# S4D taps moved from the delta-rule stage to the projection stage; delta output accumulated in one PSUM bank

**Profile.** How to read it: one execution, slowest core, us unless ns; L and a number is a source line. 1 busy time by engine, 2 the same in 40 slices (tenths; PEclk the granted TensorE clock), 3 DMA queues, 4 the chain that set the end, 5 groups by cost and what they waited for, 6 DMA issues and landing times. The chain is left out here.

```text
span 2135.4 us, 30320 instructions
## 1 busy us (share of the span) xinstructions
PE 1704.9 (80%) x9645; PEld 1315.8 (62%) x9646; DVE 1504.9 (70%) x4457; ACT 761.2 (36%) x1433; POOL 439.0 (21%) x334
## 2 busy tenths in 40 slices
PE   5988733899989938888546699999998755899997
PEld 3666632898988923554424465556655555799996
DVE  6666587888888737897566898888986324366565
ACT  4434394232333224443213134533443320233232
POOL 1221201443444200000000132131321200222221
PEclk8767655777877858777667799999999865899998
DMA  7623354111211131110030000000000050666652
GB/s 178 168 86 97 89 176 155 41 42 41 61 41 41 27 116 40 31 39 20 10 112 3 2 1 11 12 2 10 11 10 10 10 172 0 228 189 200 200 188 60
DMA packets 188407, 156.44 MB, mean 73 GB/s; under 512 B 109873, under 2 KB 165364, under 8 KB 186906
## 3 DMA queue, kind: packets, MB, share of 16 engines
q1 hardware_dynamic: 180762, 133.27, 21.2%
q0 software_dynamic: 7552, 22.03, 3.5%
HBM read 123.28 MB, written 41.42 MB: 77 GB/s over the span
## 5 line engine op out<-in xcount | busy, mean ns | idle before, releaser
L2266 ACT ACTIVATE expert_hT<-expert_h_bank,expert_b1s 128x128 f32<-128x128 f32 x320 | 91.1, 368 | 192.1 <-PE expert_h_bank L2238 192.1
L2238 PE MATMUL expert_h_bank<-expert_xT,expert_w1s 128*128 128x128 f32 x1280 | 152.2, 278 | 0.0
L2238 PEld LDWEIGHTS expert_h_bank<-expert_xT,expert_w1s 128*128 128x128 f32 x1280 | 148.4, 194 | 0.6
L2250 PE MATMUL expert_o_bank<-cross_w_all,expert_hT 128*128 x640 | 144.6, 379 | 0.0
L1796 POOL TENSOR_TENSOR dec_fo<-dec_fo,keep_x_all 128x1024 f32<-128x1024 f32 x8 | 21.6, 2699 | 554.0 <-ACT dec_fo L1692 554.0
L2250 PEld LDWEIGHTS expert_o_bank<-cross_w_all,expert_hT 128*128 128x128 f32 x640 | 118.6, 190 | 14.5
L1563 PE MATMUL dec_r_bank<-dec_xfT,dec_w 128*128 128x512 f32 x256 | 113.9, 603 | 6.6 <-ACT dec_xfT L1705 6.6
L1586 PE MATMUL dec_o_bank<-dec_w,dec_hid 128*128 128x256 f32 x512 | 111.9, 379 | 0.8 <-ACT dec_hid L1711 0.8
L348 DVE SCALAR_TENSOR_TENSOR qkv_conv<-qkv_pre,qkv_taps,qkv_conv 128x512 f32<-128x512 f32 x144 | 96.4, 743 | 15.0 <-ACT qkv_conv L307 14.9
L1586 PEld LDWEIGHTS dec_o_bank<-dec_w,dec_hid 128*128 128x128 f32 x512 | 97.2, 190 | 14.8 <-ACT dec_hid L1711 1.6
L250 PE MATMUL qkv_mm_bank<-qkv_xt,qkv_w 128*128 128x512 f32 x192 | 95.2, 656 | 12.9 <-DMA qkv_xt<-in_x_T 11.6
(11 more groups left out here) (446 smaller groups left out, 4235.9 us busy)
## 6 DMA issues: line engine op xcount, KB each, us to landing
expert_w1s<-in_L_ffn_W SPq DMA_DIRECT2D x40, 1024.0 KB, 5.6
toeplitz<-in_fir_pad SPq DMA_DIRECT2D x8, 1024.0 KB, 13.5
qk_T<-qkv_act POOLq DMA_DIRECT2D x32, 256.0 KB, 5.3
long_toep<-toeplitz SPq DMA_DIRECT2D x8, 1024.0 KB, 4.8
delta_kq<-qk_T SPq DMA_DIRECT2D x32, 256.0 KB, 3.3
cross_w_all<-in_L_ffn_W SPq DMA_DIRECT2D x8, 1024.0 KB, 10.7
expert_b2s<-in_L_ffn_b SPq DMA_DIRECT2D x40, 128.0 KB, 2.9
qkv_xt<-in_x_T SPq DMA_DIRECT2D x8, 512.0 KB, 4.9
```

Of the source, the lines that this page charges most:

```text
L2238: mm = nc.tensor.matmul(hb[par][i][:, m * P:(m + 1) * P], w1s[:, slot, k, f:f + P], xT[:, par, k], start=(k == 0), stop=(k == KD - 1))
L2250: mm = nc.tensor.matmul(ob[par][:, 0:D], hT[:, par, k], w2f[:, bass.ds(e * (HT * D) + k * D, D)], start=(k == 0), stop=(k == HT - 1))
L2266: ins = nc.scalar.activation(hT[:, par, f], hb[par][i][:, m * P:(m + 1) * P], ACT.Gelu, bias=b1s[:, slot, f:f + 1])
```

**Timings so far.**

| | us |
|---|---|
| median of 3 runs | 2128.67 |
| the profiled execution, own time | 2137.17 |
| its span in the profile | 2135.4 |
| TensorE busy | 1704.9 (80%) |
| VectorE busy | 1504.9 (70%) |
| ScalarE busy | 761.2 (36%) |
| GpSimd busy | 439.0 (21%) |
| mean granted TensorE clock | 0.804 |

**Computes.**

```python
# attention: q, k, v = silu(causal_conv4(x @ W)); chunked delta rule over 4 heads of 64
q, k = l2norm(q), l2norm(k)
oi = qi @ S + attn @ u2                 # delta output of a chunk: state read plus chunk part
S  = S + k_i.T @ u2
# cross attention: taps of the S4D filter, 256 channels x 512 taps, from 64 complex states
dtA = exp(log_dt)[:, None] * (A_re + 1j * A_im)
dC  = (C_re + 1j * C_im) * (exp(dtA) - 1) / A
K   = 2 * einsum('dn,dnl->dl', dC, exp(dtA[:, :, None] * arange(512))).real
```

**Change tried.** The coefficients move, as they are, from the long-filter stage into the first round of the projection pipeline. The taps move from the delta stage into the projection pipeline, 32 channels for each of the 8 sequences instead of 16 for each of the 16 pairs, in single buffers laid over tiles that are unused at that time; the offset of the phases is added by ScalarE (Identity with a bias) instead of VectorE, and the 4 quarters of the taps are stored by 4 DMAs instead of being picked out by 4 copies. The store of k on GpSimd's queue becomes a step of its own behind the phases. In the delta stage the state read and the chunk part of the output accumulate in one PSUM bank per pair, and ScalarE writes them out with the scale rq, in 8 activations of 128x64.

```diff
-KG = 16
+KG = 32                                  # projection stage:
+                def taps(u, par, n):     # TensorE
+                    pe.wait_ge(cc_done, u + 1)
+                    pe.wait_ge(pre_done, min(u * 6 + 16, 6 * B) if isinstance(u, int) else u * 6 + 16)
+                    for g in range(KG // 4):
+                        mm = nc.tensor.matmul(bank[0][:, g * 4 * KI:(g + 1) * 4 * KI], pj[...], cc[...], start=True, stop=True)
+                    mm.then_inc(tap_done, 1)
-                pipeline(pe, B, [(2, turns), (0, products)])
+                pipeline(pe, B, [(2, turns), (0, products), (2, taps)])
+                def waves(u, par, n):    # ScalarE
+                    act_e.wait_ge(ph_done, u + 1)
+                    nc.scalar.activation(arg, arg, ACT.Exp).then_inc(ex_done, 1)
+                    nc.scalar.activation(ph[:, :, 0:KJ], ph[:, :, 0:KJ], ACT.Identity, bias=off[:, 0:1])
+                    nc.scalar.activation(ph[:, :, KJ:KJ + KI], ph[:, :, KJ:KJ + KI], ACT.Identity, bias=off[:, KJ:KJ + 1]).then_inc(ex_done, 1)
+                def sines(u, par, n):
+                    act_e.wait_ge(red_done, u + 1)
+                    nc.scalar.activation(ph, ph, ACT.Sin, scale=SIN).then_inc(sn_done, 1)
-                pipeline(act_e, B, [(1, silu), (2, copy_turned), (0, copy_out)])
+                pipeline(act_e, B, [(2, sines), (1, silu), (2, copy_turned), (0, copy_out), (2, copy_taps), (0, coefficients), (1, waves)])
+                def reduce(u, par, n):   # VectorE
+                    dve.wait_ge(ex_done, u * 2 + 2)
+                    ch = Chain(dve, g_step, u)
+                    ch(nc.vector.tensor_scalar(whole, ph, ROUND, ROUND, ALU.add, ALU.subtract))
+                    nc.vector.tensor_tensor(ph, ph, whole, ALU.subtract).then_inc(red_done, 1)
+                def powers(u, par, n):
+                    dve.wait_ge(sn_done, u + 1)
+                    at_least(dve, tap_done, u)
+                    TT(pj, arg[:, :, 0:KJ], ph[:, :, 0:KJ], ALU.mult)
+                    TT(arg[:, :, KJ:KL], arg[:, :, KJ:KL], ph[:, :, KJ:KL], ALU.mult).then_inc(pw_done, 1)
...
+                    TT(cc, cc, cb, ALU.add).then_inc(cc_done, 1)
-                pipeline(dve, B, [(2, copy_turned), (1, short), (0, convolve)])
+                pipeline(dve, B, [(2, reduce), (2, copy_turned), (1, short), (2, powers), (0, convolve), (0, coefficients)])
+                def phases(u, par, n):   # GpSimd
+                    pool.wait_ge(kern_done, 1)
+                    at_least(pool, cc_done, u)
+                    nc.gpsimd.tensor_tensor(arg, per_head(a[:, bass.ds(u * KG, KG)], KL), over_heads(lrow[:], KG), ALU.mult)
+                    nc.gpsimd.tensor_tensor(ph, per_head(w_[:, bass.ds(u * KG, KG)], KL), over_heads(lrow[:], KG), ALU.mult).then_inc(ph_done, 1)
-                pipeline(pool, B, [(1, squares)])
+                pipeline(pool, B, [(1, squares), (1, phases), (1, store_k)])
```

```diff
                                          # delta stage, TensorE:
-                            mm = MM(two_heads(Ob[e], 0)[:, h], kq[:, par, e, h], now[:, par, e, h], start=True, stop=True)
+                            mm = MM(two_heads(Ob[par], e)[:, h], kq[:, par, e, h], now[:, par, e, h], start=(e == 0 and h == 0), stop=False)
...
-                            mm = MM(half(Ob[e], 1)[:, h], att[:, par, e, h], z[:, e, h], start=True, stop=True)
+                            mm = MM(half(Ob[par], e)[:, h], att[:, par, e, h], z[:, e, h], start=False, stop=(e == 1 and h == NH - 1))
-                pipeline(pe, NP, [(2, recall), (1, join), (2, first), (2, taps), (1, turned), (2, second), (0, gram), (2, third), (2, finish), (0, gram_q)])
+                pipeline(pe, NP, [(2, recall), (1, join), (2, first), (1, turned), (2, second), (0, gram), (2, third), (2, finish), (0, gram_q)])
+                def output(w, par, n):   # ScalarE
+                    act.wait_ge(o_done, w + 1)
+                    for e in range(2):
+                        dst, src, r = tile_of(do_flat, w, e), half(Ob[par], e), scal(rq, w, e)
+                        for h in range(NH):
+                            ins = nc.scalar.activation(dst[:, h], src[:, h], ACT.Copy, scale=r[:, h:h + 1])
+                    ins.then_inc(o_out, 1)
-                pipeline(act, NP, [(1, waves), (2, recalled), (2, first), (2, taps), (1, sines), (2, second)])
+                pipeline(act, NP, [(2, first), (2, second), (2, output)])
-                        TT(tile_of(do_flat, w, e), half(Ob[e], 1), tile_of(do_flat, w, e), ALU.add).then_inc(o_step[e], 1)
-                        TT(tile_of(do_flat, w, e), tile_of(do_flat, w, e), per_head(scal(rq, w, e), HD), ALU.mult)
-                pipeline(dve, NP, [(1, join), (2, recall), (1, spread_join), (1, reduce), (1, turned), (2, second), (1, powers), (2, finish)])
+                pipeline(dve, NP, [(1, join), (2, recall), (1, spread_join), (1, turned), (2, second), (2, finish)])
```

More of the change, by code:

```diff
@@ L36 @@
 SIN = 6.2831850
+KG = 32
+KJ = 32
+KI = S // KJ
+KL = KJ + 2 * KI
 ROUND = 1.5 * 2.0 ** 23
@@ L170, in qkv_stage @@
         ab = sc.sb("ab", [P, 2, NC, NH, BLK])
+        ldt, Ar, Ai, Cr, Ci, a, w_, alpha, beta_k, lrow, off = [
+            keep["kernel_" + n] for n in ("ldt", "Ar", "Ai", "Cr", "Ci", "a", "w", "alpha", "beta", "lrow", "off")]
+        H = P // 2
+        room = keep["do_all"][:].rearrange("p t e -> p (t e)")
+        dt, th, em, e1, er, ei, t0, t1, t2, t3, sh, co = [room[:, i * D:(i + 1) * D] for i in range(12)]
+        arg, ph, whole = [room[:, i * KG * KL:(i + 1) * KG * KL].rearrange("p (g l) -> p g l", g=KG) for i in range(3)]
+        o = 3 * KG * KL
+        pj = room[:, o:o + KG * KJ].rearrange("p (g l) -> p g l", g=KG)
+        o += KG * KJ
+        cb, cc = [room[:, o + i * KG * KI:o + (i + 1) * KG * KI].rearrange("p (g l) -> p g l", g=KG) for i in range(2)]
+        tap = keep["fl_all"][:].rearrange("p t e -> p (t e)")[:, 0:KG * KI].rearrange("p (g c i) -> p g c i", c=4, i=KI)
         bank = [sc.ps(f"mm{i}") for i in range(3)]
@@ L199, in qkv_stage @@
         qk_out, k_out = keep["qk_out"], keep["k_out"]
+        kern_step, kern_act, kern_done = sc.sem("kernel_step"), sc.sem("kernel_act"), sc.sem("kernel_done")
+        ph_done, ex_done, sn_done, g_step, red_done = [sc.sem(n) for n in ("phase_done", "exp_done", "sin_done", "reduce_step", "reduced")]
+        pw_done, c_step, cc_done, tap_done, tap_ev, taps_out = [
+            sc.sem(n) for n in ("powers_done", "coeffs_step", "coeffs_done", "taps_done", "taps_copied", "taps_stored")]
         qk_dst = d["qk_T"].rearrange("(m p) (c b t) -> p m c b t", p=P, b=B, t=P)
@@ L223, in load, with store_taps @@
                             kernel_loads(sp, d, keep)
-                        toeplitz_rows(sp, d, keep, range(*[(0, 0), (0, 2), (2, 5), (5, FIR_PARTS)][u]))
+                        toeplitz_rows(sp, d, keep, range(*[(0, 0), (0, 2), (2, 5), (5, FIR_PARTS), (0, 0), (0, 0), (0, 0), (0, 0)][u]))
                 own_dst = d["blocks"].rearrange("(c b h q) i j -> (q i) c b h j", c=NC, b=B, h=NH)
+                taps_dst = d["taps"].rearrange("c l -> (c l)").rearrange("(u g c j i) -> c j u g i", g=KG // 4, c=4, j=KJ, i=KI)
+                def store_taps(u, par, n):
+                    sp.wait_ge(tap_ev, u + 1)
+                    for c in range(4):
+                        sp.dma_start(taps_dst[c][:, bass.ds(u, 1)].rearrange("j u g i -> j (u g) i"), tap[c * KJ:(c + 1) * KJ, :, c]).then_inc(taps_out, 16)
                 fs_dst = d["short"].rearrange("(c b p) e -> p c b e", b=B, p=P)
@@ L234, in store @@
                         sp.dma_start(own_dst[:, c, bass.ds(u, 1)].rearrange("p b h j -> p (b h) j"), ab[:, par, c]).then_inc(own_out[par], 16)
-                pipeline(sp, B, [(0, load), (2, store)])
+                pipeline(sp, B, [(0, load), (2, store), (3, store_taps)])
+                sp.wait_ge(taps_out, 16 * 4 * B)
                 for par in range(2):
@@ L246, in products @@
                     pe.wait_ge(x_in[par], n * 16 + 16)
+                    at_least(pe, tap_ev, u - 2)
                     for m in range(6):
@@ L292, in turns @@
                     mm.then_inc(own_done, 1)
-                pipeline(pe, B, [(2, turns), (0, products)])
+                def taps(u, par, n):
+                    pe.wait_ge(cc_done, u + 1)
+                    pe.wait_ge(pre_done, min(u * 6 + 16, 6 * B) if isinstance(u, int) else u * 6 + 16)
+                    for g in range(KG // 4):
+                        mm = nc.tensor.matmul(bank[0][:, g * 4 * KI:(g + 1) * 4 * KI], pj[:, 4 * g:4 * g + 4].rearrange("p c j -> p (c j)"),
+                                              cc[:, 4 * g:4 * g + 4].rearrange("p c i -> p (c i)"), start=True, stop=True)
+                    mm.then_inc(tap_done, 1)
+                pipeline(pe, B, [(2, turns), (0, products), (2, taps)])
             @block.scalar
@@ L328, in copy_turned, with coefficients, copy_taps @@
```

(169 more changed lines are left out.)

19 lines of the change are left out of this document (removed).

**Effect.** Run time went up by 4.3%.

The changed kernel takes 2220.02 us (median of 4 runs, 2216.4 to 2224.48) against 2125.99 us before: a ratio of 1.0426, 95% interval 1.0389 to 1.0464. The forecast was 2200 us, within 2095 to 2280. The profiled execution of the kernel before is one of its slower ones (2137.17 us), so the two profiles differ by 83 us where the medians differ by 94.

| stage, us | before | after | difference |
|---|---|---|---|
| projection, to VectorE's last work | 264.8 | 442.9 | +178.1 |
| long filter, to VectorE's first work in the delta stage | 104.3 | 99.7 | -4.6 |
| delta, to VectorE's first work in gating | 396.9 | 308.5 | -88.4 |
| all later stages | 1369.4 | 1367.7 | -1.7 |
| span | 2135.4 | 2218.8 | +83.4 |

A forecast was written before the change was run, and what follows sets the result against it. The prediction took a loop through VectorE and TensorE to bound the projection, and the two engines to limit each other in the delta stage. Its sum, +165 - 13 - 80, about +70 us, gave 2200 us, from 2095 to 2280.

The forecast's parts named there:

- The loop through VectorE, TensorE and ScalarE: Projection stage: no engine full, a loop through VectorE and TensorE sets the time; added work costs some 20 us per sequence.
- strongest case for a faster kernel: Projection loses only 70 us, TensorE takes 16.5 us per delta pair, 112 us less: about 2075 us; faster given 0.26.
- the reduction: Projection, VectorE's half of the loop: the phase reduction at 128x2048 takes 4.5 us per sequence.
- GpSimd beside the convolution: Projection: GpSimd's doubled phases run beside the convolution and stretch VectorE's work, adding 3.5 us per sequence.
- the work that ScalarE's order puts ahead of the copies: Projection: sine, table load and six SiLUs stand between convolution and head sums, about 7 us more per sequence.
- The powers: Projection, VectorE's half of the loop: the powers take 4.8 us per sequence.
- Fill and drain: Projection's ends: 17 us for the coefficients at the start and one later round to drain, within 165 us added.
- what the coefficients return: Long-filter stage: the coefficients leave its end, which saves 13 us.
- VectorE's lighter load: Delta stage: VectorE loses nearly half its work, so 16 pairs fall from 23.5 to about 18.5 us, 80 us.

**Why the prediction was right in direction and where its terms were off.**

The main cause of the slower time is the projection stage. Its round of one sequence grew from 31.1 to 51.8 us, because the new work of the taps lay on the path through VectorE, TensorE and ScalarE instead of in their waits. The stage grew by 178 us, while the delta stage gave back 88 and the long-filter stage 5. The prediction had this balance, 165 against 80 and 13, and came out 20 us low. By the profiles it had the projection 13 us too small, the return of the long-filter stage 8 too large and that of the delta stage 8 too small. The last two cancel by luck; the rest of the 20 us lies mostly between the profiles' difference, 83 us, and that of the medians, 94.

**The loop through VectorE, TensorE and ScalarE.** The prediction read the projection as a serial loop in which no engine is full and work added to either half counts in full, some 20 us per sequence. The runs bear this out: the round grew by 20.7. Moving ScalarE's sines behind the copies of the turned tiles alone brought the kernel from 2220 to 2174 us; cutting GpSimd's phase products to one channel alone (most of the taps' angles left out), to 2174.5; both, to 2132.9, with a round of 38.8. In the round the two edits add, 13.0 us, and the phase reduction and the products of the powers on VectorE, 8.3 us on the timeline, account for the rest. The prediction's strongest case for a faster kernel, that the new work mostly fits into VectorE's waits (2075 us, below its own range), does not hold: the reduction and the powers add to the round in full.

**The mis-sized term: GpSimd beside the convolution.** The prediction gave it 3.5 us per round, from how far GpSimd stretched VectorE's subtraction of the phases before: about what one such subtraction loses, at twice the size. It was 6.6: both GpSimd products of 4.1 us fall on the convolution, and each holds one of its steps, usually 0.74 us long, for up to 4.11. In their old place, the delta stage, the products held VectorE too, but less: the rounding and the subtraction of the phases lost some 28 us there over the whole stage, where the convolution and the short filter now lose some 44. Both are estimates: 16 roundings and 16 subtractions took 18.4 and 40.1 us where they need 0.69 and 1.23 each, and 13 steps now last 3.4 us longer than usual. Part of the old products ran beside instructions that read PSUM, which were not held (last section). Two other terms were forecast too large: the reduction at 4.5 where it took 3.5, and the work that ScalarE's order puts ahead of the copies at 7 where it took 5.8. The powers took 4.9 against 4.8. The round came out at the forecast because these errors cancelled, which is luck.

**Fill and drain.** From the first head sums to the last but one, six rounds, the profile shows 306.9 us against 185.8, 121 more. The start, up to the first head sums, cost 32 us more, 18.6 of them the coefficients. The end cost 25 more; 11.0 of them are VectorE's wait, ahead of the last sequence's reduction, for the phases and the exponential, with no other work left to cover it. That is 178 us in all, where the prediction had 165.

**The step that failed: what the coefficients return.** The prediction took the 13 us that they had held at the end of the long-filter stage as saved; the stage gave back 4.6. Before, the second store of the inverses was issued at 346.4 us and the next stage's first load followed at 361.0, after the coefficients; after, the store went out at 526.3 and the load followed at 533.9. So the coefficients had run beside the 7.6 us that pass behind the store in any case, and only 7 us of them were on the path. At the start of the stage 2 us were lost again: 17.0 us instead of 15.1 pass from VectorE's last work in the projection to its first on the inverses.

**The delta stage.** 80 us were forecast and 88 measured; over the middle of the stage TensorE rose from 91% to 98% busy and its granted clock from 0.80 to 0.92. The prediction named one cause, VectorE's lighter load. The runs show two parts that are worth more together than one by one. With taps and coefficients moved and the old output path kept, the delta stage took 355.6 us instead of 396.9, and the kernel 2267.7; accumulating the output in one bank took off 48 us more. The same output part on the old kernel gave 0.4% (ratio 0.9958, interval 0.9921 to 0.9996). With the taps still there VectorE was 80% busy and TensorE's clock stayed at 0.81. Of the 48 us some three fifths go with shorter matmuls, as the clock rose from 0.84 to 0.92, and two fifths with less idle time of TensorE. This is an estimate from two windows of 200 us: per matmul 128.7 ns busy and 9.1 idle with the old output path, 116.8 and 2.1 with the new. Whether the clock rose because the waits became shorter was not shown by a run of its own.

**To carry to other kernels.**

Idle time on every engine does not make a stage free to take more work. Moved work is free only where it fills a wait without making that wait end later: follow one round of the stage from engine to engine and see on which leg each new instruction, and each new position in an engine's order, falls. A step that waits late (here the sines) belongs behind the steps that are already able to run; that order alone was worth 46 us here. Two parts of one change can be worth more together than one by one, so time them apart and together before one is kept or dropped.

**What the runs showed of the hardware.**

A VectorE instruction with two SBUF inputs can be held for the whole of a GpSimd product: the convolution step's maximum is 4111 ns beside GpSimd products of 4.1 us, and 783 ns with those products cut. Instructions with one input in PSUM were not held. In the delta stage before the change VectorE adds a tile in PSUM to one in SBUF, and 24 of the 32 additions ran for more than half of their time beside a GpSimd product. By tile (min/median/max ns), this addition, then the rounding of one SBUF tile and the subtraction of two:

```profile
L957 DVE TENSOR_TENSOR delta_TTf<-delta_D_bank,delta_TTf x32: 680/691/692, 383.2 to 730.9; 128x512 f32<-128x512 f32 x32
```

```profile
L993 DVE TENSOR_SCALAR delta_whole<-delta_ph x16: 693/694/2275, 380.2 to 728.3; 128x1024 f32<-128x1024 f32 x16
L994 DVE TENSOR_TENSOR delta_ph<-delta_ph,delta_whole x16: 1226/2805/2806, 381.9 to 729.0; 128x1024 f32<-128x1024 f32 x16
```

One pair of chunks shows both cases. The subtraction is held beside the first GpSimd product, and two of the additions take their usual time beside the second:

```profile
562.49 2.37 POOL L923 TENSOR_TENSOR delta_arg<-kernel_a,kernel_lrow 128x1024 f32<-128x1024 f32 x1 [11.18 <-PE delta_G_bank L858]
564.83 2.88 POOL L925 TENSOR_TENSOR delta_ph<-kernel_w,kernel_lrow 128x1024 f32<-128x1024 f32 x1
```

```profile
563.14 2.81 DVE L994 TENSOR_TENSOR delta_ph<-delta_ph,delta_whole 128x1024 f32<-128x1024 f32 x1
565.98 1.29 DVE L957 TENSOR_TENSOR delta_TTf<-delta_D_bank,delta_TTf 128x512 f32<-128x512 f32 x2
```

For the rounding it mattered which engine began first. Where it began some 0.1 us ahead of the GpSimd product it took its 0.69 us (at 562.41, the product at 562.49); where the product was 0.3 us ahead it took 2.27 (at 584.87, the product at 584.57).

The Trainium skill, GPSIMD Engine Reference, section 1. Specifications, says that GpSimd shares its SBUF interfaces with VectorE, in contention with VectorE instructions that have two SBUF inputs or run in a two-port mode. The trace agrees for two inputs: the subtraction (1226 to 2806 ns) was held, the additions out of PSUM (692 ns at most) were not. The rounding has one SBUF input and was held too (693 to 2275 ns); by that rule it would have to run in a two-port mode, which no row names.
